# Quantised gated cross-attention with a LUT feed-forward: index spreads in three parts, bias additions tile by tile, another order at the end, and no dummy matmuls in the steady tiles

## The chip, the cores and the metric

One NeuronCore of a Trainium2 chip runs the kernel. The metric is the device time of one execution in microseconds (us), the median of several runs. The profiled execution is a single one; its span is the time from its first to its last recorded instruction.

## The reference, cut to what matters

x has 1024 tokens of 256 values (8 tiles of 128 tokens), the context 1024 keys; there are 16 heads of width 16. Three index matrices pick the weights of the feed-forward from a table of 16 values.

```python
q = fq_sym((layernorm(x) @ Wq + bq) * 0.25)         # int8 grid per token and head
k = fq_sym(ctx @ Wk + bk);  v = fq_sym(ctx @ Wv + bv)  # v: one scale per column
p = fq_unsigned(softmax(q @ k.T))                   # 16 heads x 1024 x 1024
x = x + tanh(g_xattn) * (p @ v @ Wp + bp)
y = layernorm(x)
h = silu(y @ lut[gate_idx].T) * (y @ lut[up_idx].T)  # 688 wide
x = x + tanh(g_ffn) * (h @ lut[down_idx].T)
```

## The kernel before, in words

Each engine has its own instruction stream, written out by hand; semaphores tie them. The main loop runs over 128 *units*, u = 16 t + h: tile t of queries, head h. For one unit PE computes scores of 128 queries by 1024 keys in two matmuls (`scores`, L937), DVE takes the bias of the exponential, the quantisation's largest value, from them (`max_unit`, L773), and ACT writes the quantised exponentials as 16-bit numbers (`exp_unit`, L601). For each pair of units SP issues one DMA transpose of the probabilities (`transpose_probs`, L314), and PE multiplies them with v six units later (`times_v`, L960). There are three pair buffers until unit 34 and six (the "rooms") from there; two or three score buffers in PSUM.

Ahead of the loop: projections of k, q and v, their quantisation, a DMA transpose for each of four blocks of keys (`transpose_keys`, L294), one for each tile of queries (`transpose_q`, L306), two for v (L299). Keys are held as four 16-bit parts: ACT writes two (L562), DVE the third (`second_part`, L726), and POOL repeats it as the fourth (`repeat_lower_part`, L400). PE runs 60 dummy matmuls first (`WARM`, L863).

Decoding the weights of the feed-forward lies beside units 0 to 32. ACT casts the indices to 16 bits (L544); SP writes them to DRAM in another order (`keep_indices`, L319) and then reads each of 16 rows back into 8 partitions (`spread_indices`, L328), in six transfers of 1280 to 1472 KB: the first two ahead of the loop, then one each at units 3, 7, 11 and 15. DVE marks where each index has its value (`mark_places`, L764, two operations for each of 30 pieces), PE picks the table's values with these marks (L1020), ACT stores them (L610), and POOL adds three parts (L443, L445). All SP transfers stand in one queue, in the order of the code.

From tile 2 on the feed-forward of tile t-2 lies beside the units of tile t: a transpose of y (L966), gate and up in six chunks of 128 (`gate_up`, L992), copy and tanh on ACT (L633, L635), three operations for each of three groups on POOL (`gate_times_up`, L469 to L473), `down` (L1001) and the `result` on DVE (L806). The output projection of tile t-1 (L985), its residual (L788), and the normalisation of it (DVE L794 to L801, then nine small steps and yn on POOL, `newton`, L454 to L462) lie there too. In these tiles PE runs six dummy matmuls at h = 0, 4 and 10 (`TOUCH` and `IDLE`, L1059). POOL adds the scaled bias bp to all eight tiles of x in units 0 to 7 (L480). After unit 127 the last work of tiles 6 and 7 follows in the order written at the end of the PE stream.

## Time and profile before

| | |
|---|---|
| median of 3 runs | 327.96 us (326.58 to 329.81) |
| the profiled execution | 325.28 us |
| its span | 323.5 us |
| granted TensorE clock, mean | 0.82 |
| busy share PE / DVE / ACT / POOL | 77% / 73% / 64% / 51% |

A share is an average over very different stages: loading and projecting (0 to 46 us), units 0 to 32 with the decoding (46 to 139 us), the steady tiles (139 to 289 us), and the end (289 to 323.5 us). Each has to be read by itself. A time on the SP queue is that of issuing a transfer, not of the transfer; when it is long, the queue was held.

### The profile page before, as it was taken

How to read it: one execution, taken by the hardware profiler on the slowest of the kernel's cores; microseconds unless marked ns; L12 is line 12 of the kernel's file. 1: busy time of each engine (PE TensorE's matmuls, PEld its weight loads, DVE VectorE, ACT ScalarE, POOL GpSimd, SP SyncE). 2: the span in 40 equal slices, each digit the busy share in tenths (PEclk: the TensorE clock that was granted, in tenths of full speed). 3: DMA queues.
4: the chain of work that ended last, by engine and by line, in shares of the span. 5: the costliest groups of instructions: out<-in, count | busy, mean ns of one | idle time of the engine just before them, and what ended most of it. 6: DMA issues, size and time to landing. Idle time of an engine off the chain costs nothing. (4 is left out here: it accounts for less than half of the span.)

```text
span 323.5 us, 7187 instructions
## 1 busy us (share of the span) xinstructions
PE 248.7 (77%) x2672; PEld 172.7 (53%) x2672; DVE 236.2 (73%) x477; ACT 207.1 (64%) x386; POOL 166.6 (51%) x329
## 2 busy tenths in 40 slices
PE   7994017787418288779989989899999879968595
PEld 7651005554306145547657657657657556647484
DVE  1899637999809499968799799699799788870200
ACT  1355019765606377778789889879979958963112
POOL 1567710889616345594375375465466441354624
PEclk9999555755555555959999999999999979999959
DMA  7859999999988978779999999999999998964000
GB/s 269 269 204 240 202 223 197 205 180 211 223 165 183 190 145 122 98 151 186 195 152 203 220 182 176 227 178 184 247 155 207 204 207 166 191 142 88 18 0 16
DMA packets 166406, 56.79 MB, mean 176 GB/s; under 512 B 161378, under 2 KB 164580, under 8 KB 165604
## 3 DMA queue, kind: packets, MB, share of 16 engines
q1 hardware_dynamic: 164704, 55.15, 89.2%
q10 hardware_dynamic: 1668, 1.18, 1.2%
q8 instruction: 21, 0.34, 0.4%
q14 instruction: 13, 0.11, 0.1%
HBM read 13.85 MB, written 2.11 MB: 49 GB/s over the span
## 5 line engine op out<-in xcount | busy, mean ns | idle before, releaser
L773 DVE TENSOR_SCALAR_CACHE_REDUCE ctxT_sb<-S 128x1024 f16<-128x1024 f32 x128 | 152.8, 1218 | 31.5 <-PE S L937 30.8
L601 ACT ACTIVATE work<-S,ebias 128x1024 uint16<-128x1024 f32 x80 | 88.7, 1111 | 59.9 <-DVE ctxT_sb L773 59.2
L937 PE MATMUL S<-keysT,qT 64*128 64x512 f16 x256 | 57.0, 445 | 42.6 <-DMA qT<-qparts 27.8
L601 ACT ACTIVATE spread<-S,ebias 128x1024 uint16<-128x1024 f32 x48 | 53.1, 1110 | 6.3 <-DVE ctxT_sb L773 6.0
L469 POOL TENSOR_TENSOR vT<-vT 128x256 f32<-128x256 f32 x24 | 17.4, 727 | 57.0 <-ACT vT L633 57.0
L937 PEld LDWEIGHTS S<-keysT,qT 64*128 64x128 f16 x256 | 12.5, 95 | 62.4 <-DMA qT<-qparts 17.7
L764 DVE TENSOR_SCALAR marks<-spread,group_sb 128x1280 bf16<-128x1280 bf16 (+3 forms) x60 | 34.3, 612 | 7.5 <-issue 4.9
L443 POOL TENSOR_TENSOR parts<-parts 128x160 f32<-128x160 f32 (+3 forms) x30 | 15.7, 522 | 29.0 <-ACT parts L610 28.9
L1020 PE MATMUL S<-pickers,marks 128*128 128x48 bf16 (+1 forms) x536 | 25.1, 209 | 4.8 <-DVE marks L764 3.6
L1001 PE MATMUL B<-wd,vT 128*128 128x256 f32 x96 | 27.5, 414 | 1.3 <-POOL vT L473 0.7
L1020 PEld LDWEIGHTS S<-pickers,marks 128*128 128x128 bf16 (+1 forms) x536 | 22.3, 114 | 8.7 <-issue 4.2
L992 PE MATMUL B<-yT,wg 128*128 128x128 f32 x144 | 26.2, 306 | 0.2
L992 PE MATMUL B<-yT,wu 128*128 128x128 f32 x144 | 22.4, 279 | 0.0
L992 PEld LDWEIGHTS B<-yT,wg 128*128 128x128 f32 x144 | 19.6, 198 | 4.6 <-ACT yT L623 1.8
L960 PEld LDWEIGHTS A<-vint,spread 128*128 128x128 f16 x384 | 13.3, 96 | 13.9 <-issue 13.2
L960 PE MATMUL A<-vint,spread 128*128 128x16 f16 x384 | 16.7, 171 | 4.5 <-ACT oT L617 2.4
L1001 PEld LDWEIGHTS B<-wd,vT 128*128 128x128 f32 x96 | 17.2, 198 | 5.4 <-POOL vT L473 1.5
L992 PEld LDWEIGHTS B<-yT,wu 128*128 128x128 f32 x144 | 19.5, 197 | 0.0
L454 POOL TENSOR_SCALAR nt<-rs,var 128x1 f32<-128x1 f32 x24 | 8.2, 340 | 20.2 <-DVE rs L801 18.4
L473 POOL TENSOR_TENSOR vT<-vT 128x256 f32<-128x256 f32 x24 | 17.4, 724 | 2.0
L610 ACT COPY parts<-S 128x480 f32<-128x480 f32 (+3 forms) x30 | 15.2, 507 | 2.7 <-POOL wg L445 1.7
L806 DVE SCALAR_TENSOR_TENSOR x_sb<-B,tg2h,x_sb 128x256 f32<-128x256 f32 x8 | 3.9, 481 | 17.8 <-PE B L1001 17.8
(142 smaller groups left out, 450.7 us busy)
## 6 DMA issues: line engine op xcount, KB each, us to landing
spread<-idx_dram SPq DMA_DIRECT2D x2, 1472.0 KB, 10.1
spread<-idx_dram SPq DMA_DIRECT2D x2, 1376.0 KB, 10.2
spread<-idx_dram SPq DMA_DIRECT2D x2, 1280.0 KB, 9.0
idx_dram<-idx SPq DMA_DIRECT2D x3, 344.0 KB, 8.4
ctxT_sb<-ctxT SPq DMA_DIRECT2D x2, 512.0 KB, 4.6
out<-x_sb SPq DMA_DIRECT2D x8, 128.0 KB, 2.3
x_sb<-x SPq DMA_DIRECT2D x1, 896.0 KB, 13.6
wg<-idx SPq DMA_DIRECT2D x1, 688.0 KB, 7.2
```

The costliest lines, as they stand in the source:

```text
L443: pool.tensor_tensor(part(0), part(0), part(1), ALU.add).then_inc(s["sum_step"], 1)
L469: pool.tensor_tensor(gu[:, 1, :], gu[:, 0, :], gu[:, 1, :], ALU.mult).then_inc(s["gated_ready"], 1)
L473: pool.tensor_tensor(h, h, gu[:, 1, :], ALU.mult).then_inc(s["h_ready"], 1)
L601: nc.scalar.activation(probs[pair_buffer(p)][:, j, :], score_buffer(u)[:, :], ACT.Exp, bias=ebias[u % 3][:, :], scale=-1.0, accum_out=psum ...
L610: nc.scalar.copy(parts[i % 2][0:rows, :, 0:cols], decode_bank(i)[0:rows, 0:3 * PARTS].rearrange("p (e c) -> p e c", e=3)[:, :, 0:cols]).th ...
L764: last = nc.vector.tensor_scalar(target, source, group_sb[:, v:v + 1], None, ALU.is_equal)
L773: nc.vector.tensor_scalar(junk[:, u % 2, :], score_buffer(u)[:, :], math.log(PMAX), None, ALU.add, ALU.min, accum_out=ebias[u % 3][:, :]). ...
L937: last = nc.tensor.matmul(score_buffer(u)[:, c * HALF:(c + 1) * HALF], qT[t % 2][c * R:(c + 1) * R, h, :], keysT[c * R:(c + 1) * R, h, :], ...
L960: last = nc.tensor.matmul(O[:, h * D:(h + 1) * D], probsT[pair_buffer(p)][:, j, i, :].bitcast(fp16), vint[:, i, h * D:(h + 1) * D], start= ...
L992: last = nc.tensor.matmul(bank[:, half + j * P:half + (j + 1) * P], w[:, k, c * P:(c + 1) * P], yT[:, k, :], start=(k == 0), stop=(k == CC ...
L1001: last = nc.tensor.matmul(B[:, 0:C], hT[:, c * P:(c + 1) * P], wd[:, c, :], start=(c == 0), stop=(c == FCH - 1))
L1020: last = nc.tensor.matmul(target, hot[i % HOTS][v][:, first:first + rows], pickers[:, v, :, :], start=(v == 0), stop=(v == VP - 1))
```

## The change

1. **Spreads dealt out.** Each spread is now three transfers: 64 partitions (32 to 95, four of the eight groups of all 16 rows), then 32 partitions (0 to 31) and 32 (96 to 127) for the other four groups of rows 0 to 7 and 8 to 15. The `group` table and the pickers follow (one DVE operation more).
2. **Start.** `WARM` is 36 for 60. The two bias rows are loaded ahead of Wk. The index matrices 1 and 2 are loaded from ACT's queue, behind Wp, not from SP's. SP writes their 16-bit forms to DRAM after the transposes of keys and of q. For key blocks 2 and 3 DVE writes the third and the fourth part itself in two operations, POOL's repeats go, and the transpose waits for DVE. `second_part(3)` stands ahead of the pickers.
3. **Bias additions** of bp at h = 6 of each tile, for that tile.
4. **No dummy matmuls** at h = 0, 4, 10 of tiles 2 to 7; 24 of them once, ahead of the end.
5. **The end.** The probabilities of units 126 and 127 are transposed singly. The attention of the last units and the projection of tile 7 come earlier between the chunks of tile 6; the nine steps of the inverse root, yn and the gating of tile 7 are on DVE; `down` of tile 6 has a bank of its own and is split around the chunks of tile 7.

```diff
-    WARM = 60
+    WARM = 36
-    TOUCH = 6
+    TAIL_TOUCH = 24
...
+        hT_last = spread[0][:, IC - 2 * FCH * P:IC].bitcast(fp32)
...
+        def down_bank(p):
+            return S[0][:, 0:C] if p == NT - 2 else B[:, 0:C]
+        SPREAD_PARTS = ((slice(0, IR), slice(0, VG // 2), P // 4),
+                        (slice(0, IR // 2), slice(VG // 2, VG), 0),
+                        (slice(IR // 2, IR), slice(VG // 2, VG), 3 * P // 4))
...
-            for m in range(1, MATS):
-                sp.dma_start(idx_sb[m], idx[m, :, :]).then_inc(in_idx[m], 16)
             def transpose_keys(b):
-                sp.wait_ge(s["kparts_ready"], b + 1)
+                if b < 2:
+                    sp.wait_ge(s["kparts_ready"], b + 1)
+                else:
+                    sp.wait_ge(s["klo_ready"], b + 1)
...
+            def transpose_last(u):
+                p, j = divmod(u, 2)
+                i = pair_buffer(p)
+                sp.wait_ge(s["probs_ready"], u + 1)
...
+                sp.dma_start_transpose(probsT[i][:, j, :, :], probs[i][:, j, :]).then_inc(s["last_landed"] if j else probsT_landed[i], 16)
...
-                sp.dma_start(spread[m % 2][:, cols], idx_dram[m, :, cols].unsqueeze(1).broadcast_to(
-                    [IR, VG, cols.stop - cols.start])).then_inc(in_spread[m][c], 16)
+                for rows, groups, first in SPREAD_PARTS:
+                    n = rows.stop - rows.start
+                    sp.dma_start(spread[m % 2][first:first + 4 * n, cols], idx_dram[m, rows, cols].unsqueeze(1).broadcast_to(
+                        [n, VG // 2, cols.stop - cols.start])).then_inc(in_spread[m][c], 16)
...
             spread_indices(0, 0)
-            keep_indices(1)
-            keep_indices(2)
             for b in range(KB):
                 transpose_keys(b)
             transpose_q(0)
+            keep_indices(1)
+            keep_indices(2)
...
-                if t == 0 and h < NT:
-                    pool.tensor_tensor(x_sb[:, h, :], x_sb[:, h, :], bp_sb[:, :], ALU.add).then_inc(s["xbias_ready"], 1)
+                if h == XBIAS:
+                    pool.tensor_tensor(x_sb[:, t, :], x_sb[:, t, :], bp_sb[:, :], ALU.add).then_inc(s["xbias_ready"], 1)
...
-            act.dma_start(wkv_sb[:, :, 0:C], Wkv.rearrange("(k p) n -> p k n", p=P)[:, :, 0:C]).then_inc(s["in_wk"], 16)
             act.dma_start(bias_row[:, 0:C], bkv[0:C].rearrange("(o n) -> o n", o=1)).then_inc(s["in_bias"], 16)
             act.dma_start(bias_row[:, C:2 * C], bq.rearrange("(o n) -> o n", o=1)).then_inc(s["in_bias"], 16)
+            act.dma_start(wkv_sb[:, :, 0:C], Wkv.rearrange("(k p) n -> p k n", p=P)[:, :, 0:C]).then_inc(s["in_wk"], 16)
...
+            for m in range(1, MATS):
+                act.dma_start(idx_sb[m], idx[m, :, :]).then_inc(in_idx[m], 16)
...
+                    for j in range(2):
+                        last = nc.vector.tensor_tensor(k[:, j, :, 2:4, :], z[:, j, :, :].unsqueeze(2).broadcast_to([P, H, 2, D]),
+                                                       k[:, j, :, 0:2, :], ALU.subtract)
...
+            def invert_std2(p):
+                dve.wait_ge(s["magic_ready"], p + 1)
+                n = 0
+                for i in range(3):
+                    a, b = rs[i], rs[i + 1]
+                    chain(nc.vector.tensor_scalar(nt1[:, :], a[:, :], a[:, 0:1], var2[:, 0:1], ALU.mult, ALU.mult), "last_newton", n + 1)
+                    chain(nc.vector.tensor_scalar(nt2[:, :], nt1[:, :], -0.5, 1.5, ALU.mult, ALU.add), "last_newton", n + 2)
+                    chain(nc.vector.tensor_scalar(b[:, :], a[:, :], nt2[:, 0:1], None, ALU.mult), "last_newton", n + 3)
+                    n += 3
+                dve.wait_ge(s["yT_ready"], p)
+                nc.vector.tensor_scalar(yn[:, :], x_sb[:, p, :], mv2[:, 0:1], rs[3][:, 0:1], ALU.subtract, ALU.mult).then_inc(s["yn_ready"], 1)
+
+            def gate_times_up(p, g):
+                n = FG * p + g
+                gu, h = gate_and_up[n % 2], hT_last[:, g * GU_W:(g + 1) * GU_W]
+                dve.wait_ge(s["gate_up_stored"], n + 1)
+                chain(nc.vector.tensor_tensor(gu[:, 1, :], gu[:, 0, :], gu[:, 1, :], ALU.mult), "last_gated", g + 1)
+                dve.wait_ge(s["tanh_ready"], n + 1)
+                nc.vector.scalar_tensor_tensor(h, h, 1.0, gu[:, 1, :], ALU.add, ALU.mult).then_inc(s["last_h_ready"], 1)
...
-                if t and h == RESID + 1:
+                if t and h == (RESID + 1 if t < NT - 1 else RESID):
...
-                if t >= 2 and h in IDLE:
-                    for i in range(TOUCH):
-                        nc.tensor.matmul(AT[:, 0:P], identb[:, :], identb[:, :], start=True, stop=True)
...
+            last = NT - 1
+            for u in (NU - LAG, NU - LAG + 1):
+                times_v(u)
+            keep_warm(AT, TAIL_TOUCH)
+            transpose_y(last - 1)
+            pe.wait_ge(s["yT_stored"], last)
+            pe.wait_ge(s["probs_ready"], NU - 2)
+            for c in range(FB):
+                gate_up(last - 1, c, S[0][:, 0:2 * GU_W])
+            for u in range(NU - LAG + 2, NU):
+                times_v(u)
...
+            down(last - 1, range(2 * FB))
+            transpose_y(last)
+            pe.wait_ge(s["yT_stored"], NT)
+            for c in range(FCH):
+                gate_up(last, c, S[c // FB][:, 2 * GU_W:4 * GU_W])
+                if c == FB - 1:
+                    down(last - 1, range(2 * FB, FCH))
+            pe.wait_ge(s["x1_ready"], NT)
+            down(last, range(FCH))
```

SP's queue at the start, before: `idx_dram<-idx` are the writes of the 16-bit indices, `spread<-idx_dram` the spreads, `keysT<-work` the transposes of the keys.

```order
L288 DMA x_sb<-x 128x7x256
L290 DMA wu<-idx 128x1376
L290 DMA wd<-idx 128x1376
L319 DMA idx_dram<-idx 128x1376
L328 DMA spread<-idx_dram 128x1x5120
L319 DMA idx_dram<-idx 128x1376 x2
L294 DMA_TRANSPOSE keysT<-work 128x16x128 x4
L306 DMA_TRANSPOSE qT<-qparts 128x16x128
L328 DMA spread<-idx_dram 128x1x5888
```

The same place in SP's queue of the changed kernel:

```order
L300 DMA x_sb<-x 128x7x256
L340 DMA idx_dram<-idx 128x1376
L350 DMA spread<-idx_dram 64x1x5120
L350 DMA spread<-idx_dram 32x1x5120 x2
L307 DMA_TRANSPOSE keysT<-work 128x16x128 x4
L319 DMA_TRANSPOSE qT<-qparts 128x16x128
L340 DMA idx_dram<-idx 128x1376 x2
L350 DMA spread<-idx_dram 64x1x5888
L350 DMA spread<-idx_dram 32x1x5888 x2
```

The loads of two index matrices have left this queue, their two writes to DRAM now stand behind the five transposes, and each spread is three transfers.

PE near the end, before: L992 is gate or up of one chunk of tile 6, L960 the product with v, `L966` with onorm the transpose of tile 7's attention output, L985 its output projection, L1001 `down` of tile 6, `L966` with yn the transpose of y of tile 7.

```order
L992 MATMUL S<-yT,wg 128x128 x2
L992 MATMUL S<-yT,wu 128x128 x2
L960 MATMUL A<-vint,work 128x16 x8
L960 MATMUL A<-vint,ctxT_sb 128x16 x16
L966 MATMUL A<-ident,onorm 128x128 x2
L992 MATMUL S<-yT,wg 128x128 x2
L992 MATMUL S<-yT,wu 128x128 x2
L992 MATMUL S<-yT,wg 128x128 x2
L992 MATMUL S<-yT,wu 128x128 x2
L985 MATMUL B<-wp_sb,oT 128x256 x2
L1001 MATMUL B<-wd,vT 128x256 x6
L966 MATMUL A<-ident,yn 128x128 x2
```

The same place in the changed kernel, behind the product with v of unit 127 (L1051, L1025, L1044 and L1063 are the lines for the same four kinds):

```order
L1051 MATMUL S<-yT,wg 128x128 x2
L1051 MATMUL S<-yT,wu 128x128 x2
L1025 MATMUL A<-ident,onorm 128x128 x2
L1051 MATMUL S<-yT,wg 128x128 x2
L1051 MATMUL S<-yT,wu 128x128 x2
L1044 MATMUL B<-wp_sb,oT 128x256 x2
L1051 MATMUL S<-yT,wg 128x128 x2
L1051 MATMUL S<-yT,wu 128x128 x2
L1051 MATMUL S<-yT,wg 128x128 x2
L1051 MATMUL S<-yT,wu 128x128 x2
L1063 MATMUL S<-wd,vT 128x256 x4
L1025 MATMUL A<-ident,yn 128x128 x2
```

Ahead of these rows stand four of tile 6's six chunks before (with the first row's), and two now. So the product of unit 127 now stands behind two chunks, not four, the projection of tile 7 behind four, not six, and two of the six matmuls of `down` have moved behind the transpose of yn.

## Rows read from the trace of the kernel before

**Rows 1.** Windows by stage: length, busy time of each engine, clock, DMA share, GB/s.

```profile
core 0: us, PE busy (x) PEld busy (x) DVE busy (x) ACT busy (x) POOL busy (x), PEclk, DMA share, GB/s
0.00:45.80 45.80, 26.25 (x145) 17.60 (x145) 28.59 (x68) 13.11 (x18) 23.49 (x60) 0.84 0.87 235
45.80:139.10 93.30, 61.12 (x865) 39.94 (x863) 75.74 (x144) 57.70 (x110) 48.85 (x86) 0.55 0.97 175
189.20:239.30 50.10, 46.53 (x509) 31.81 (x507) 44.21 (x90) 43.71 (x83) 27.47 (x54) 1.00 1.10 196
289.20:323.50 34.30, 23.52 (x178) 20.32 (x178) 3.69 (x13) 8.46 (x19) 16.50 (x32) 0.90 0.19 41
```

**Rows 2.** Waits of the whole span: total us, times, longest us.

```profile
PE S L937 <- DMA qT<-qparts: 27.8, 2, 16.9
...
DVE marks L764 <- issue: 4.9, 1, 4.9
```

**Rows 3.** Timeline of the start: dummies, DVE's last step ahead of the loop, unit 0.

```profile
1.93 5.96 PE L863 MATMUL S<-identb 128*128 128x128 bf16 x60 [1.93 <-POOL ident L367]
...
37.48 0.15 DVE L845 TENSOR_SCALAR tg2h<-tg 128x1 f32<-128x1 f32 x1
...
45.83 1.22 DVE L773 TENSOR_SCALAR_CACHE_REDUCE ctxT_sb<-S 128x1024 f16<-128x1024 f32 x1 [8.21 <-PE S L937]
```

**Rows 4.** Timeline of SP's queue: start, time that issuing held SP.

```profile
22.08 0.54 SPq L328 DMA_DIRECT2D spread<-idx_dram  x1
22.66 7.27 SPq L319 DMA_DIRECT2D idx_dram<-idx  x2
29.97 10.67 SPq L294 DMA_TRANSPOSE keysT<-work  x4
...
52.30 2.05 SPq L314 DMA_TRANSPOSE work<-work  x1
...
60.47 6.79 SPq L314 DMA_TRANSPOSE zq_both<-work  x1
...
71.80 8.12 SPq L314 DMA_TRANSPOSE ctxT_sb<-work  x1
...
83.65 8.01 SPq L314 DMA_TRANSPOSE work<-work  x1
...
101.46 7.54 SPq L314 DMA_TRANSPOSE zq_both<-work  x1
```

**Rows 5.** Groups of DVE in 45.8 to 139.1: busy us, mean ns, idle before.

```profile
L773 DVE TENSOR_SCALAR_CACHE_REDUCE ctxT_sb<-S 128x1024 f16<-128x1024 f32 x34 | 41.2, 1214 | 17.9 <-PE S L937 17.8
L764 DVE TENSOR_SCALAR marks<-spread,group_sb 128x1280 bf16<-128x1280 bf16 (+3 forms) x60 | 34.3, 612 | 7.5 <-issue 4.9 <-PE S L1020 2.5
```

**Rows 6.** Timeline of PE around one of 18 groups of dummies.

```profile
197.15 0.50 PE L1059 MATMUL A<-identb 128*128 128x128 bf16 x6
197.58 0.39 PE L937 MATMUL S<-keysT,qT 64*128 64x512 f16 x2
```

**Rows 7.** Timeline of the end.

```profile
291.60 0.41 PE L966 MATMUL A<-ident,yn 128*128 128x128 f32 x2 [2.85 <-issue]
292.47 0.71 PE L992 MATMUL S<-yT,wg 128*128 128x128 f32 x4 [0.46 <-ACT yT L623]
...
300.22 1.03 PE L985 MATMUL B<-wp_sb,oT 128*128 128x256 f32 x4
...
302.86 0.15 DVE L801 TENSOR_SCALAR rs<-bits 128x1 int32<-128x1 int32 x1
303.13 0.34 POOL L454 TENSOR_SCALAR nt<-rs,var 128x1 f32<-128x1 f32 x1
...
307.63 0.69 PE L966 MATMUL A<-ident,yn 128*128 128x128 f32 x2 [2.95 <-POOL yn L462]
...
317.80 0.73 POOL L469 TENSOR_TENSOR vT<-vT 128x256 f32<-128x256 f32 x1
...
319.75 1.13 PE L1001 MATMUL B<-wd,vT 128*128 128x256 f32 x4 [0.73 <-POOL vT L473]
320.92 0.48 DVE L806 SCALAR_TENSOR_TENSOR x_sb<-B,tg2h,x_sb 128x256 f32<-128x256 f32 x1 [15.72 <-PE B L1001]
```

**Rows 8.** Windows of the chunks of tile 7, either side of the clock's rise.

```profile
307.50:314.30 6.80, 6.21 (x28) 5.81 (x29) 0.00 (x0) 1.37 (x3) 1.11 (x3) 0.50 0.00 0
314.30:318.00 3.70, 3.69 (x29) 3.23 (x28) 0.00 (x0) 1.92 (x4) 2.78 (x6) 1.00 0.00 0
```

More of the change, by code:

```diff
@@ L285, in _ @@
             sp.dma_start(idx_sb[0], idx[0, :, :]).then_inc(in_idx[0], 16)
-            sp.dma_start(entry[:, :], lut.unsqueeze(0).broadcast_to([IR, VG, VP])).then_inc(s["in_entry"], 16)
+            for rows, groups, first in SPREAD_PARTS:
+                sp.dma_start(entry[first:first + 4 * (rows.stop - rows.start), :], lut[groups, :].unsqueeze(0).broadcast_to(
+                    [rows.stop - rows.start, VG // 2, VP])).then_inc(s["in_entry"], 16)
             sp.dma_start(group_sb[:, :], group).then_inc(s["in_entry"], 16)
             sp.dma_start(x_sb[:, 1:NT, :], x.rearrange("(t p) c -> p t c", p=P)[:, 1:NT, :]).then_inc(s["in_x"], 16)
-            for m in range(1, MATS):
-                sp.dma_start(idx_sb[m], idx[m, :, :]).then_inc(in_idx[m], 16)
             def transpose_keys(b):
-                sp.wait_ge(s["kparts_ready"], b + 1)
+                if b < 2:
+                    sp.wait_ge(s["kparts_ready"], b + 1)
+                else:
+                    sp.wait_ge(s["klo_ready"], b + 1)
                 sp.dma_start_transpose(keysT[:, :, b * P:(b + 1) * P].bitcast(u16),
@@ L327, in spread_indices @@
                 cols = slice(0, HEAD_COLS[m]) if c == 0 else slice(HEAD_COLS[m], IC)
-                sp.dma_start(spread[m % 2][:, cols], idx_dram[m, :, cols].unsqueeze(1).broadcast_to(
-                    [IR, VG, cols.stop - cols.start])).then_inc(in_spread[m][c], 16)
+                for rows, groups, first in SPREAD_PARTS:
+                    n = rows.stop - rows.start
+                    sp.dma_start(spread[m % 2][first:first + 4 * n, cols], idx_dram[m, rows, cols].unsqueeze(1).broadcast_to(
+                        [n, VG // 2, cols.stop - cols.start])).then_inc(in_spread[m][c], 16)
             def store(t):
@@ L346, in _ @@
                 t, h = divmod(u, H)
-                if u % 2:
+                if u >= NU - 2:
+                    transpose_last(u)
+                elif u % 2:
                     transpose_probs(u // 2)
@@ L661, in _ @@
             store_yT(NT - 2)
-            for g in range(FG):
+            store_gate_up(NT - 2, 0, S[0][:, 0:2 * GU_W])
+            store_oT(NT - 1)
+            for g in range(1, FG):
                 store_gate_up(NT - 2, g, S[g][:, 0:2 * GU_W])
-                if g == 1:
-                    store_oT(NT - 1)
             store_yT(NT - 1)
@@ L699, in make_pickers @@
                 dve.wait_ge(s["consts"], 5)
-                dve.wait_ge(s["in_entry"], 32)
-                chain(nc.vector.tensor_reduce(same_row[:, :], ident[:, :].rearrange("p (r v) -> p r v", r=IR), AX.X, ALU.add), "entry_step", 1)
+                dve.wait_ge(s["in_entry"], 16 * (len(SPREAD_PARTS) + 1))
+                nc.vector.tensor_reduce(same_part[:, :], ident[:, :].rearrange("p (r v) -> p r v", v=VG // 2), AX.X, ALU.add).then_inc(s["entry_step"], 1)
                 chain(nc.vector.tensor_copy(entry_hi[:, :, 0], entry[:, :]), "entry_step", 2)
@@ L706, in make_pickers @@
                 chain(nc.vector.tensor_copy(entry_hi[:, :, 2], entry_rest[:, :, 1]), "entry_step", 6)
+                both = same_part[:, :].rearrange("p (h q c) -> p h q c", h=2, q=2)
+                chain(nc.vector.tensor_tensor(same_row[:, :].rearrange("p (h c) -> p h c", h=2), both[:, :, 0, :], both[:, :, 1, :],
+                                              ALU.add), "entry_step", 7)
                 nc.vector.tensor_tensor(pickers[:, :, :, :].rearrange("p v e r -> p (v e) r"),
@@ L855, in _ @@
             guess_rstd2(NT - 1, 1)
+            invert_std2(NT - 1)
+            gate_times_up(NT - 1, 0)
             result(NT - 2)
+            gate_times_up(NT - 1, 1)
+            gate_times_up(NT - 1, 2)
             result(NT - 1)
@@ L998, in down @@
                 for c in chunks:
-                    if c % FB == 0:
+                    if c % FB == 0 and p < NT - 1:
                         pe.wait_ge(s["h_ready"], FG * p + c // FB + 1)
-                    last = nc.tensor.matmul(B[:, 0:C], hT[:, c * P:(c + 1) * P], wd[:, c, :], start=(c == 0), stop=(c == FCH - 1))
+                    elif c % FB == 0:
+                        pe.wait_ge(s["last_h_ready"], c // FB + 1)
+                    h = hT if p < NT - 1 else hT_last
+                    last = nc.tensor.matmul(down_bank(p), h[:, c * P:(c + 1) * P], wd[:, c, :], start=(c == 0), stop=(c == FCH - 1))
                 if FCH - 1 in chunks:
@@ L1118 @@
     rows_of_16 = lambda i: i.reshape(-1, 16, i.shape[1]).transpose(1, 0, 2).reshape(128, -1)
+    p = np.arange(128)
+    group = p % 4 + 4 * (p // 32 % 3 == 0)
     arrays = {
@@ L1134 @@
                          rows_of_16(a["L0_ffn_down_idx"])]),
-        "group": np.stack([np.arange(128) % 8, np.arange(128) % 8 + 8], axis=1).astype(np.float32),
+        "group": np.stack([group, group + 8], axis=1).astype(np.float32),
     }
```

76 lines of the change are left out of this document (35 added, 41 removed).

## The prediction

> **What bounds the kernel now.** I read the windows by stage first [rows 1]. No engine fills the span, but the four stages differ. In the start (0 to 45.8 us) DVE, the busiest on the way to the first unit, works 28.6 us; in the stage with the decoding (45.8 to 139.1) DVE is busy 75.7 of 93.3 us while the DMA share is 0.97; in a pair of steady tiles PE has 46.5 of 50.1 us, DVE 44.2, ACT 43.7 and the DMA engines over 1.0; in the end, 34.3 us long, nobody but PE works much and PE only two thirds. Then the waits [rows 2]: PE waited 27.8 us for two transposes of q, once for 16.9 us ahead of unit 0 and once for 10.9 ahead of unit 16. So a DMA queue sets both. The SP queue says why [rows 4]. The transposes of the keys could not be issued before 29.97, since two writes to DRAM held SP from 22.66, and of the ordinary 2.05 us that issuing a transpose takes, the one behind a spread takes 6.8 to 8.1 us: four such rows. In the decoding stage DVE's idle time of 17.6 us is put to scores that come late (17.8) and to marks that wait (7.5, of which 4.9 in one piece, for the last spread) [rows 5, 2]. In the steady tiles the reader is to see four resources within a tenth of each other, and in the end a chain through all engines, one step at a time [rows 7].
>
> All sums are made against the profiled execution (325.28 us, 323.5 of it span); the median of the runs shown, 327.96, is 2.7 higher, which I add at the end.
>
> **The start: 5 us.** Unit 0 starts on DVE at 45.83, having waited 8.2 us; DVE's own work ahead of it ended at 37.63 [rows 3]. Now the four key transposes no longer stand behind the two writes: the first may be issued behind the spread, at about 24 instead of 29.97, the last when DVE has written its parts. At 2.5 us each (10.67 for four) and as much for q they land some 6 us earlier, at about 39, when DVE becomes the last: its list grows by some 1.3 us for the wider parts of two blocks, 1.5 us of waiting that the pickers had filled, and a small step, 37.6 + 3 = 40.6. Against that, 24 dummies less free PE 24 x 0.1 = 2.4 us earlier [rows 3], of which about 1 reaches DVE. So unit 0 comes at about 40.7 for 45.8: 5 us. The bounds: 0, if the transposes stay where they are, since x, the indices and the first spread fill the DMA engines anyway; 8.2, if DVE gets no longer. POOL's repeats cost nothing before or after, since SP waited for the queue, not for them. The two index loads on ACT's queue have the same engines to run on; I take them at nothing, with up to 2 us of the start either way.
>
> **The decoding stage: 10 us.** The spreads are read into SBUF as before, byte for byte; only which partitions one transfer writes is new. A transpose behind a spread holds SP for (6.79 + 8.12 + 8.01 + 7.54) - 4 x 2.05 = 22.3 us more than usual, 5.6 us for each spread [rows 4]. If the spreads ran at twice the speed, half would go, 11 us on this chain, and with it the wait for q of unit 16 and the late marks. DVE idles 17.6 us here, so at most that can be won. POOL's eight additions in units 0 to 7 leave the stage too; I count nothing for it, since POOL works only 48.9 of the 93.3 us. But DVE's 75.7 us stay and the DMA engines remain almost as loaded, so two nearly full resources will still wait for each other. I take 10, between 0 (the spread is as slow as before) and 17.6.
> A rule speaks for it: the Trainium skill, "SBUF — State Buffer", section "Door 1: The DMA port swizzle", has four neighbouring partitions share a port, and partitions 32 apart too. Rows of eight partitions in step then use half of the ports at a time, and 32 to 95 use all. No row shows ports; by it the spread would take half its time, the 11 us above.
> Another speaks against it: "DMA: Bandwidth & Descriptors", section "Why a DMA increments its semaphore by 16 and not by 1", gives a transfer the largest divisor up to 16 of its outer sizes as its number of engines, the lowest-numbered ones. A transfer of 8 rows would have 8 engines, and both of these the same 8, which then carry 12 of 16 shares. That is the third rival.
>
> **The steady tiles: 3 us.** One group of six dummies takes 197.58 - 197.15 = 0.43 us of PE [rows 6], 18 groups 7.7. Without them PE has 46.5 - 6 x 0.43 = 43.9 us of work in two tiles, just below DVE's 44.2 [rows 1]. So PE stops being the fullest, and DVE, ACT and the DMA engines take over: of the 1.3 us a tile I take 0.5, for six tiles 3 us, between 0 and 7.7. The bias additions, 0.7 us of POOL at h = 6, lie beside 27 of 50 us that POOL works; their residual comes five units later. The granted clock is 1.00 in these tiles [rows 1], that is 2.4 GHz, and PE is 93% busy there, 88% without the dummies. I expect it to stay.
>
> **The end: 9.5 us.** From 289.2 to 323.5 the chain is [rows 7]: y of tile 6 transposed at 291.60, four chunks, products with v, projection at 300.22, residual and root seed until 303.01, nine steps and yn on POOL until 307.63, six chunks of tile 7, three POOL steps from 317.80, `down`, and the result at 320.92. The terms:
> - The seed of tile 6's root comes a unit (50.1 / 32 = 1.57 us) earlier, so y is transposed 1.5 us earlier. The 24 dummies stand in what PE waits there (2.85).
> - The product of unit 127 no longer stands behind the third and fourth chunk, and the projection behind four chunks, not six. A chunk, eight matmuls as recorded, is 8 x 3.7 / 29 = 1.0 [rows 8]. The transposes of the last pair must still land, so of two chunks, 2.0, and half a transpose, 1.3, I count 2.5 beside the first term: 4.0 for both, in which the projection starts at about 296.2.
> - Nine steps and yn: 307.63 - 303.01 = 4.6 on POOL; on DVE nine at about 0.19 (0.15 and the hand-over) and 0.4 make 2.1. Gain 2.5.
> - The chunks of tile 7: before, in 307.5 to 314.3, at clock 0.50 (1.2 GHz), 28 matmuls in 6.2 us, against 29 in 3.7 at 1.00 [rows 8]. PE fell after its wait for yn. Now the four chunks of `down` and two chunks fill most of this wait, so the clock should hold: gain 2.5 to 3. Two chunks of `down` (two of the six; two took 1.13 at 319.75, nearer 0.9 in a stream) now stand among them: -0.9. Together 1.9.
> - The gating of the last group: 317.80 to 319.75 on POOL, 1.95; two DVE operations of under 0.48 make about 0.85. Gain 1.1.
> Sum 4.0 + 2.5 + 1.9 + 1.1 = 9.5; bounds 5, if the clock falls again and the landing sets the first term, and 11.
>
> **Sum.** 5 + 10 + 3 + 9.5 = 27.5; 325.3 - 27.5 = 297.8, and with 2.7 for the median 300.5. I say 300.
>
> **The rivals.**
> 1. *The spreads are as slow as before*, since reading them from DRAM, not writing them, sets their speed. For it: the source rows are the same, and GB/s in this stage is 175 on average, which no row splits. Against it: the start moves 235 GB/s with plain loads [rows 1]. Then the 10 us of the stage go, only the earlier start, the tiles and the end are left: 328 - 17.5 = 310.5.
> 2. *The start gives nothing*: transposes are hidden behind loads anyway, and the spread of matrix 0 lands as late. 328 - 22.5 = 305.5.
> 3. *Eight engines carry the dealt transfers*, at the old speed a share. A hold of 5.6 + 2.05 = 7.6 us becomes 7.6 x 12/8 = 11.4, 3.8 more for each of four: the stage loses 15 instead of winning 10, and 328 - 27.5 + 25 = 325.5. With full ports, as in the first rule of the Trainium skill, and 12 of 16 shares, as in its second, a spread would take 12/16 of the old time, between forecast and rival 1.
> 4. *The clock falls in the steady tiles*, slower than before: without dummies a stretch in which PE waits might drop it to 0.50. The price from rows 8 and 1: a matmul at half clock takes 1.7 times (6.21 for 28, 3.69 for 29), so 22 us of PE a tile become 37, 12 us over its 25. From about 2.3 of the six tiles at half clock on it eats the 27.5; with all six it would be 300 + 72 = 372, with three 336. Against it: PE stays 88% busy.
>
> **How the numbers follow.** The forecast has 0.6, rival 1 0.17, rival 2 0.1, rival 3 0.09, rival 4 0.04. The range reaches from 291 (15 in the decoding stage, 5 in the tiles) to 313 (rival 1 with 2.5 for the spread of runs). A measurement tells about 1% (3.3 us) from no change. Faster by more: forecast, rivals 1 and 2 and two thirds of 3: 0.93; within: the rest of 3, 0.03; slower: rival 4, 0.04.
>
> **What the trace would show.** Right: keys' transposes issued at about 24, unit 0 on DVE at 40 to 42; holds behind spreads of 4 to 5 us; no wait of PE for q over 3 us but the first; unit 33 at about 124; tiles of 24.5 us at clock 1.00; an end of about 25 us from the last unit, with the chunks of tile 7 in 4 us. Wrong: holds of 7 us or more (rivals 1 and 3), unit 0 after 44 (rival 2), clock 0.50 between tiles 3 and 7 (rival 4), or tiles still of 25 us.

## The result, and the profile after

The changed kernel takes 313.45 us (median of 4 runs, 311.11 to 314.67), the one before 328.88 beside it: ratio 0.952, 95% interval 0.943 to 0.961. A second measurement gave 0.952 again (0.946 to 0.958). So it is faster, by 15 us where 28 were forecast, and the time lies just above the range of 291 to 313. Ratios and their intervals leave out runs that lie over 1.5% above the fastest of the same kernel. The profiled execution took 312.98 us (span 310.9) for 325.28 (323.5): 12.6 us of span to find.

The windows by stage of the kernel after (columns as in [rows 1]; the second ends about 1 us after unit 33 starts, as before):

```profile
0.00:44.48 44.48, 26.43 (x121) 16.75 (x121) 29.20 (x72) 13.21 (x18) 23.62 (x58) 0.86 0.88 231
44.48:133.80 89.32, 57.87 (x859) 38.20 (x857) 74.40 (x144) 57.25 (x109) 43.91 (x80) 0.60 0.95 189
189.20:239.30 50.10, 44.63 (x458) 29.84 (x457) 42.91 (x87) 42.35 (x81) 27.76 (x54) 0.97 1.05 193
282.90:310.90 28.00, 22.34 (x208) 19.76 (x206) 9.68 (x31) 9.59 (x21) 7.48 (x13) 1.00 0.25 52
```

Against [rows 1], PE has 1.9 us less to do in a pair of tiles and DVE 1.3 less in the decoding stage, yet the DMA share is as high (0.95). Only the last window is very different. For exact lengths I use the starts of single units on VectorE: unit 0 at 45.83 before and 44.48 after, unit 32 at 136.77 and 131.78, unit 127 at 288.07 and 282.87. So the start gave 1.4 us, units 0 to 32 gave 3.6, units 32 to 127 gave 0.2, and the end, 35.4 and 28.0 long, 7.4.

The start, in the timeline of PE and DVE after (compare [rows 3]):

```profile
1.94 4.02 PE L919 MATMUL S<-identb 128*128 128x128 bf16 x36 [1.94 <-POOL ident L391]
7.28 3.75 PE L926 MATMUL A<-wkv_sb,ctxT_sb 128*128 128x256 f32 x8 [1.32 <-DMA wkv_sb<-Wkv]
...
39.27 0.15 DVE L897 TENSOR_SCALAR tg2h<-tg 128x1 f32<-128x1 f32 x1
44.48 1.23 DVE L805 TENSOR_SCALAR_CACHE_REDUCE ctxT_sb<-S 128x1024 f16<-128x1024 f32 x1 [5.06 <-PE S L993]
```

DVE is done at 39.4 and waits 5 us for scores. The reason is in SP's queue (start, time that issuing held SP; compare [rows 4]):

```profile
22.52 2.07 SPq L350 DMA_DIRECT2D spread<-idx_dram  x3
24.63 14.55 SPq L307 DMA_TRANSPOSE keysT<-work  x4
39.22 2.01 SPq L319 DMA_TRANSPOSE qT<-qparts  x1
...
56.24 2.76 SPq L350 DMA_DIRECT2D spread<-idx_dram  x3
59.12 6.39 SPq L327 DMA_TRANSPOSE zq_both<-work  x1
...
68.01 2.03 SPq L350 DMA_DIRECT2D spread<-idx_dram  x3
70.14 6.76 SPq L327 DMA_TRANSPOSE ctxT_sb<-work  x1
...
79.28 2.17 SPq L350 DMA_DIRECT2D spread<-idx_dram  x3
81.54 6.30 SPq L327 DMA_TRANSPOSE work<-work  x1
87.89 2.02 SPq L319 DMA_TRANSPOSE qT<-qparts  x1
...
94.82 2.55 SPq L350 DMA_DIRECT2D spread<-idx_dram  x3
97.47 6.70 SPq L327 DMA_TRANSPOSE zq_both<-work  x1
```

The keys' transposes are issued at 24.63, as forecast, but hold SP for 14.55 us, not 10.67: the first spread is ahead of them. The first of the four alone takes 6.67 us of this. Further down a hold (the time that issuing the transpose behind a spread takes) is 6.3 to 6.8 us where it was 6.8 to 8.1. That is not the forecast 4 to 5; and the issues, three for one, take 2.0 to 2.8 where one took 1.1 to 1.4. The transpose of q 1 at 87.89 stands behind such a hold. The waits after:

```profile
PE S L993 <- DMA qT<-qparts: 24.2, 2, 14.3
...
DVE marks L796 <- issue: 3.8, 1, 3.8
```

They were 27.8 and 4.9 [rows 2]: the same two waits, little shorter. DVE's idle time just ahead of `max_unit` in this stage went from 17.9 to 13.2 us [rows 5]:

```profile
L805 DVE TENSOR_SCALAR_CACHE_REDUCE ctxT_sb<-S 128x1024 f16<-128x1024 f32 x34 | 41.2, 1215 | 13.2 <-PE S L993 13.2
```

The end, in the timeline after (compare [rows 7]):

```profile
284.15 1.50 PE L919 MATMUL A<-identb 128*128 128x128 bf16 x24
...
285.49 0.39 PE L1025 MATMUL A<-ident,yn 128*128 128x128 f32 x2
...
290.10 0.36 PE L1019 MATMUL A<-vint,ctxT_sb 128*128 128x16 f16 x8 [0.81 <-DMA ctxT_sb<-work]
...
292.40 1.03 PE L1044 MATMUL B<-wp_sb,oT 128*128 128x256 f32 x4
...
297.47 0.50 DVE L846 TENSOR_SCALAR yn<-x_sb,mv,rs 128x256 f32<-128x256 f32 x1
298.02 0.20 PEld L1025 LDWEIGHTS A<-ident,yn 128*128 128x128 f32 x2 [1.48 <-DVE yn L846]
...
305.25 2.96 PE L1063 MATMUL B<-wd,spread 128*128 128x256 f32 x12
...
306.06 0.43 DVE L852 TENSOR_TENSOR vT<-vT 128x256 f32<-128x256 f32 x1 [0.83 <-ACT vT L656]
...
308.24 0.48 DVE L858 SCALAR_TENSOR_TENSOR x_sb<-B,tg2h,x_sb 128x256 f32<-128x256 f32 x1 [1.22 <-PE B L1063]
```

Step by step from unit 127: to the projection 12.2 us before and 9.5 after; from there to the transpose of yn 7.4 and 5.6; to the last gating 10.2 and 8.0; from it to the result 3.1 and 2.2. The gains are 2.6, 1.8, 2.1 and 0.9 us, 7.4 in all.

### The profile page after: what moved, and what is told of

Same layout as the page of the kernel before. It is cut to its first block and busy times, and to the rows that moved or that the text cites. A ratio compares the mean times of both kernels' runs of the same rounds, so it can differ in the third digit from the quotient of the medians.

```text
span 310.9 us, 6994 instructions
## 1 busy us (share of the span) xinstructions
PE 240.5 (77%) x2564; PEld 164.9 (53%) x2564; DVE 240.6 (77%) x496; ACT 207.0 (67%) x386; POOL 157.6 (51%) x308
## 5 line engine op out<-in xcount | busy, mean ns | idle before, releaser
L805 DVE TENSOR_SCALAR_CACHE_REDUCE ctxT_sb<-S 128x1024 f16<-128x1024 f32 x128 | 152.6, 1218 | 26.1 <-PE S L993 25.5
L993 PE MATMUL S<-keysT,qT 64*128 64x512 f16 x256 | 56.9, 444 | 42.6 <-DMA qT<-qparts 24.2
L493 POOL TENSOR_TENSOR vT<-vT 128x256 f32<-128x256 f32 x21 | 15.3, 730 | 47.2 <-ACT vT L656 47.2
L796 DVE TENSOR_SCALAR marks<-spread,group_sb 128x1280 bf16<-128x1280 bf16 (+3 forms) x60 | 33.3, 597 | 6.4 <-issue 3.8
L1051 PE MATMUL B<-yT,wg 128*128 128x128 f32 x144 | 25.7, 302 | 0.2
L1051 PE MATMUL B<-yT,wu 128*128 128x128 f32 x144 | 22.4, 279 | 0.0
L1063 PE MATMUL B<-wd,vT 128*128 128x256 f32 x72 | 22.0, 431 | 0.0
L1051 PEld LDWEIGHTS B<-yT,wg 128*128 128x128 f32 x144 | 19.2, 194 | 4.7 <-ACT yT L644 1.8
L1051 PEld LDWEIGHTS B<-yT,wu 128*128 128x128 f32 x144 | 19.4, 196 | 0.0
L478 POOL TENSOR_SCALAR nt<-rs,var 128x1 f32<-128x1 f32 x21 | 7.2, 342 | 18.6 <-DVE rs L832 17.1
L497 POOL TENSOR_TENSOR vT<-vT 128x256 f32<-128x256 f32 x21 | 15.3, 726 | 1.8
L622 ACT ACTIVATION_READ_ACCUMULATOR work<-S,ebias 128x1 f32 x80 | 15.7, 196 | 0.0
L1063 PEld LDWEIGHTS B<-wd,vT 128*128 128x128 f32 x72 | 13.2, 204 | 2.5 <-issue 1.4
```

What stands on the lines that cost most here:

```text
L493: pool.tensor_tensor(gu[:, 1, :], gu[:, 0, :], gu[:, 1, :], ALU.mult).then_inc(s["gated_ready"], 1)
L497: pool.tensor_tensor(h, h, gu[:, 1, :], ALU.mult).then_inc(s["h_ready"], 1)
L622: nc.scalar.activation(probs[pair_buffer(p)][:, j, :], score_buffer(u)[:, :], ACT.Exp, bias=ebias[u % 3][:, :], scale=-1.0, accum_out=psum ...
L796: last = nc.vector.tensor_scalar(target, source, group_sb[:, v:v + 1], None, ALU.is_equal)
L805: nc.vector.tensor_scalar(junk[:, u % 2, :], score_buffer(u)[:, :], math.log(PMAX), None, ALU.add, ALU.min, accum_out=ebias[u % 3][:, :]). ...
L993: last = nc.tensor.matmul(score_buffer(u)[:, c * HALF:(c + 1) * HALF], qT[t % 2][c * R:(c + 1) * R, h, :], keysT[c * R:(c + 1) * R, h, :], ...
```

## The experiments

Results are ratios to the kernel before, measured beside it, with the 95% interval; 1% is 3.3 us. Unit starts are from each kernel's own profiled execution.

### Each part of the change alone, on the kernel before

The change was cut into the new end (point 5, with the 24 dummies ahead of it), the dealt spreads (point 1), the new start (point 2), and the dummies of the steady tiles (point 4). The bias additions (point 3) were not taken alone, so what they give is not shown.

```diff
# the part without dummies, in whole
-                if t >= 2 and h in IDLE:
-                    for i in range(TOUCH):
-                        nc.tensor.matmul(AT[:, 0:P], identb[:, :], identb[:, :], start=True, stop=True)
```

> The kernel before, with the new end alone (last pair transposed in halves, 24 warming matmuls ahead of the end, the layer norm and the products of the last tile on VectorE, down of tile 6 in pieces). Theory: the gain is made almost only in the end, 7 to 8 of the 12.6 us of span, so the ratio to before is 0.975 to 0.98 (about 320 us). Rival (the four parts feed each other, so the end gains only because the stages ahead of it ended earlier or the clock came up): below 4 us, ratio above 0.988.

Measured 0.973 (0.967 to 0.979), 318.3 us: 9.0 us, and 28.1 us from unit 127 to the end for 35.4. The theory holds: the end is 7.3 us shorter, and the ratio is just beyond its range.

> The kernel before, with the dealt spreads alone (each spread in three transfers, the group table and the pickers to match). Theory: the packets of a spread take half their time, but the two transfers of 32 partitions ride on 8 of the 16 queue engines and three issues cost the SP queue 1.2 us more, so the ratio is 0.995 to 1.005 (within 1.5 us). Rival as predicted blind (the stage wins 10 us): ratio about 0.97. Rival 2 (the three issues and the half-used engines cost more than the packets win): 1.005 to 1.02.

0.984 (0.978 to 0.990): 5.4 us. My theory of nothing fell, and so did 0.97.

> The kernel before, with the new start alone (36 warming matmuls for 60, keys' weights third in ACT's queue, indices 1 and 2 loaded from ACT's queue and stored behind the key transposes, lower parts of keys 2 and 3 on VectorE, pickers last). Theory: unit 0 starts 1 to 2 us earlier and the decoding stage another 1 to 3 us since two index stores leave the head of the queue: ratio 0.985 to 0.995. Rival (start gives nothing or costs, because the clock rises 4 us later and the keys' weights land 2 us later): 0.998 to 1.005. Rival (as predicted blind, 5 us at the start): 0.985 or below.

0.987 (0.982 to 0.993): 3.9 us, with unit 0 at 43.9, 1.9 us earlier. Both lie in the theory's ranges.

> The kernel before, without the 18 dummy matmuls of each steady tile, and nothing else. Theory: TensorE isn't what sets a steady tile of 25 us, so the ratio is 0.997 to 1.003. Rival as predicted blind (3 us): 0.99. Rival (the dummies hold the clock, which falls without them): above 1.01, with a granted clock under 0.9 in the steady tiles.

0.997 (0.993 to 1.000), as the theory said. 18 dummies a tile are worth 1.3 us in all, 2.4 at the end of the interval. The four add up to 19.6 us, against 14 to 15 for all together; with 2 us of uncertainty on each this is no contradiction, and I make nothing of it.

### One part undone, or one order changed, in the changed kernel

> The changed kernel once more, as the mark for the three runs beside it. Theory (the four parts add up, less what they share): the parts alone gave 9.0, 5.4, 3.9 and 1.3 us, 19.6 in sum; the changed kernel was 14 to 15 below before. I expect a ratio of 0.950 to 0.957 again. Rival (the first measurement was low by chance, the parts add up in full): 0.940.

0.952 (0.946 to 0.958).

> The changed kernel with each spread in one transfer again, as before. Theory after the part alone (5.4 us): 3 to 5 us slower than the changed kernel. Rival (in the changed kernel the end of the queue's hold is what counts, and the holds behind a spread are 6.3 to 6.8 with dealt and 6.8 to 8.1 with single ones, less 1.2 for two more issues): within 1.5 us of the changed kernel.

0.967 (0.962 to 0.973): 5 us slower than the changed kernel, as the theory said.

The next kernel leaves the spreads of matrices 1 and 2 out and reads the places of matrix 0 in their stead:

```diff
-                if u in SPREADS:
-                    spread_indices(*SPREADS[u])
...
-                indices = spread[m % 2]
+                indices = spread[0]
```

> The changed kernel without the four spreads of matrices 1 and 2: their weights are decoded from the places of matrix 0 instead, with the same work on VectorE, TensorE and GpSimd. Theory (the holds behind spreads set the decoding stage): four holds of 4.5 us beyond the ordinary one and four issues of 2.3 us go, 27 us of the SP queue, of which at least 8 us shows in the time: unit 32 at 122 us or earlier for 131.8, ratio to before 0.93 or lower. Rival (VectorE with its 64 of 79 busy us and the half-speed TensorE set it): 3 us or less, unit 32 after 128.

0.922 (0.917 to 0.927), 10 us faster than the changed kernel; unit 32 starts at 122.1. The stage of units 0 to 32 is 79.7 us long there, of which DVE works 74:

```profile
42.40:122.10 79.70, 55.91 (x849) 37.22 (x847) 73.95 (x143) 55.50 (x106) 46.73 (x84) 0.63 0.72 136
```

The theory held. Dealt spreads still cost 8 us of this stage and 10 us of the time. Counted from single spreads (the run above), taking all four away is worth 10.6 us of the stage (90.3 to 79.7) and 15 us of the time (0.967 to 0.922). So the 10 us that I forecast for spreads at half their time are nearly all that the stage gains when they are gone.

```diff
-            spread_indices(0, 0)
             for b in range(KB):
                 transpose_keys(b)
             transpose_q(0)
+            spread_indices(0, 0)
```

> The changed kernel with the transposes of the keys and of q 0 ahead of the first spread on the SP queue. Theory (unit 0 waits for a queue that is in order, with the 7 us of the spread ahead of five transposes): unit 0 starts at 39.5 to 41 for 44.5, and of these 4 us at least 2 are left at unit 32, since the first marks are needed only behind unit 1. Rival (the spread lands 8 us later and the marks behind unit 1 give all of it back): unit 32 within 1 us of 131.8.

Unit 0 at 38.9 for 44.5 or 45.3, which shows what held it, but unit 16 at 92.7 and unit 32 at 131.8, as in the changed kernel. The ratio, 0.945 (0.940 to 0.951), is about 2 us better, less than the intervals tell. The rival was right: the stage gave it back.

### What the queue and the steady tiles are limited by

> The changed kernel with the four dealt spreads of matrices 1 and 2 issued from ScalarE's queue at the same units, so that SP's queue holds transposes alone. Theory (what a spread costs is mostly its place in an order: the transposes of the probabilities stand behind it for 4.5 us and behind its three issues for 2.3): 5 to 10 us faster than the changed kernel (10 was had by leaving the spreads out), ratio to before 0.925 to 0.937. Rival (the engines' time is what the spread takes, so a transpose is as late on another queue): within 2 us of the changed kernel, 0.945 to 0.957. Rival (ScalarE pays 2.3 us for each issue and is then itself late): slower than the changed kernel.

Far off. The eight runs took from 314 to 336 us, six of them above 327; the median is 334.5. The two fastest, 313.7 and 317.8, alone make 0.964 (0.956 to 0.973), and even they are no faster than the changed kernel, so the theory fell either way. The only profile is of an execution of 334.2 us, in which unit 32 starts at 155.1. In it a transpose on SP's queue was held while a spread on ScalarE's was under way:

```profile
97.77 17.94 SPq L319 DMA_TRANSPOSE qT<-qparts  x1
```

The spread issued at 92.11 landed at 115.9, 23.8 us later, where those of the changed kernel take 9 to 10. My cause "its place in an order" was wrong in this form: two queues were no better than one, and mostly worse. That the two held each other up fits their times in this one profile; what the two fastest runs did was not traced.

> The changed kernel with 60 warming matmuls and the keys' weights first in ScalarE's queue, as before. Theory (unit 0 waits for the SP queue, whose first spread waits for the indices, not for TensorE): the clock rises at 5 to 7 us instead of 10 to 11, VectorE's own work ends 1 to 2 us earlier, and unit 0 and the time stay within 1 us of the changed kernel (0.949 to 0.955). Rival (the slow first projection sets the start): unit 0 at 42 to 43, 1.5 to 2 us faster.

0.950 (0.945 to 0.955), unit 0 at 43.7, though the clock rose at 4.6 us and not at 11. The theory holds for the time. Its middle step does not: VectorE's own work ended at 39.2, no earlier than the 38.8 and 39.4 of the two profiles of the changed kernel.

The next kernel transposes only the first half of each pair from unit 32 on and leaves the second out.

> The changed kernel with only the first half of each pair of probabilities transposed from unit 32 on (the second head of a pair is multiplied with stale rows). Theory (a steady tile of 25 us is set by the DMA transposes, eight of about 2.4 us and one of q): tiles of 22 to 24 us, 6 to 15 us faster than the changed kernel over six tiles. Rival (the chain scores, maximum, exponential on VectorE and ScalarE, about 1.57 us a unit, sets it): tiles of 25 us, within 2 us of the changed kernel.

0.940 (0.935 to 0.945): 3 to 4 us are left of 6 to 15. An undisturbed tile takes 24.2 us, as in the changed kernel, so the transposes don't set it. Units 32 to 112 took 124.7 us for 126.5, and the gain lies in units 64 to 80, 24.2 us for 26.9: in this run the clock stayed at 1.00 there, and in the changed kernel it did not (more on this below).

> The kernel before with 36 dummy matmuls in a steady tile instead of 18. Theory (TensorE has slack of its own in these tiles, which is why leaving 18 out gained only 1.3 us, 0.3% and within the noise): TensorE gets 7.7 us more to do in six tiles and 2 us or less of it show, ratio 0.997 to 1.006. Rival (TensorE was just at its bound before, so that less work gains nothing but more costs in full): 1.015 to 1.024.

1.010 (1.005 to 1.015): 3.2 us, between theory and rival. The tile from unit 80 to 96 takes 24.2 us with none, 24.6 with 18 and 25.3 with 36 dummies.

### Orders of the SP queue, and two ways to deal

```diff
+                if u == 11:
+                    transpose_q(1)
                 if u in SPREADS:
                     spread_indices(*SPREADS[u])
                 n = queries_at(u - 8)
-                if n is not None:
+                if n is not None and n > 1:
```

> The changed kernel with the transpose of q 1 issued ahead of the spread (2, 0) instead of behind it and behind the pair that follows (it is ready at 79.0, the spread is issued at 81.2, the transpose at 89.7, and unit 16 stands still from 84 to 94). Theory (the decoding stage is set by this place in the queue's order, and not by the speed of a spread): unit 16 starts 6 to 8 us after unit 15 instead of 12, and at least 3 us are left at unit 32 and in the time: ratio 0.93 to 0.942. Rival (the spread then lands later and the marks or the next pair give it back): 0.948 or above, unit 32 within 1.5 us of 132 to 133.

The wait of unit 16 went (5.7 us from unit 15 to 16 for 11 to 12). But units 0 to 32 took 86.9 us, where it was 87.3 and 88.0, and the ratio is 0.946 (0.940 to 0.951), between theory and rival. The timelines of SP and DVE in this run show where the wait went:

```profile
79.65 3.54 SPq L319 DMA_TRANSPOSE qT<-qparts  x1
83.28 2.04 SPq L350 DMA_DIRECT2D spread<-idx_dram  x3
85.43 5.95 SPq L327 DMA_TRANSPOSE work<-work  x1
91.48 3.13 SPq L327 DMA_TRANSPOSE ctxT_sb<-work  x1
94.70 2.05 SPq L350 DMA_DIRECT2D spread<-idx_dram  x3
...
102.97 0.88 DVE L798 TENSOR_SCALAR marks<-spread,group_sb 128x1024 bf16<-128x1024 bf16 x2 [8.85 <-issue]
```

SP issues without a pause; what stood for q now stands for the last spread, 8.85 us, four units later ("issue" hides the releaser; the transfer landed at 102.9).

> The changed kernel with q 1 ahead of spread (2, 0), the keys and q 0 ahead of the first spread, 60 warming matmuls and the keys' weights first in ScalarE's queue. Theory (three repairs of orders that gave 3 to 5, 1 to 2 and 0 to 1 us): ratio 0.922 to 0.938, 302 to 307 us. Rival (what is won in front is lost in the decoding stage, as q3 gave back 5 of 6 us by unit 16): no better than q 1 alone.

0.936 (0.932 to 0.940), 306.4 us: unit 0 at 38.5, unit 32 at 128.6. The ratio lies in the theory's range, 3 us better than with q 1 alone.

> As the run with q 1 ahead of spread (2, 0), but with each spread in one transfer. Theory (dealing saves 1.1 us of the hold behind each of four spreads and gives half of it back in issues): 1 to 3 us slower than with dealt spreads. Rival (with q 1 out of the way the hold hides behind VectorE's work): within 1 us. Rival (dealing is worth its 5 us whatever the order): 4 to 6 us.

0.960 (0.954 to 0.967), 4.8 us slower than with dealt ones. My theory was wrong and the second rival right: dealing is worth its 5 us in either order.

> The changed kernel with the partitions 0 to 31 and 96 to 127 dealt as sixteen rows of two groups instead of eight rows of four, so that each of the three transfers is counted by 16 queue engines instead of 16, 8 and 8. Theory (what limits a packet is how many partitions in step share a port, and the two small transfers now meet on half of the ports): the packets of the first transfer stay at 385 to 441 ns, those of the other two take about twice that, the hold behind a spread stays at 6.2 to 6.8 us and the time within 1.5 us of the changed kernel. Rival (the eight lowest engines with 12 of 16 shares set the spread): all packets at 385 to 441 ns, holds of 5 to 5.5 us, and 2 us or more faster.

0.946 (0.940 to 0.951), about 2 us better than the changed kernel, which is within the intervals; holds of 6.3 to 6.9 us, as the theory said. The packets of 10,240 bytes took 516 ns in the median, where the changed kernel has 386 and single spreads 767. Both ways to deal the small transfers, eight packets in flight or sixteen slower ones, come to the same hold.

> The run with all orders mended, and the last spread (2, 1) issued behind the pair of units 12 and 13 instead of behind the pair of units 14 and 15. In the runs with q 1 ahead the wait of unit 16 went, and VectorE waited 9 us at unit 20 for this last spread instead. Theory (the SP queue is full from 24 to 107 us, and what counts is the sum of what it must do before the last spread has landed): one transpose of 3 us fewer stands ahead of it, so the wait at unit 20 shortens by about 3 us, and at unit 32 0 to 2 us of it are left; ratio 0.930 to 0.938. Rival (it was the order alone): 3 us or more faster, ratio 0.927 or below.

> As the run beside it, but with the last spread directly behind spread (2, 0). Theory (a full queue): the wait at unit 20 is gone, but the pair of units 12 and 13 is transposed 9 us later and the products with v behind it wait instead: unit 32 within 2 us of 128.6, ratio 0.930 to 0.942. Rival (order alone): 4 us or more faster, below 0.925.

0.926 (0.922 to 0.931), 304.9 us, and 0.937 (0.932 to 0.942). The first is the fastest kernel of this study, 8 to 9 us below the changed one; its interval ends just where that of the run with all orders begins (0.931 and 0.932), and moving the spread one step further took the gain back. The first ratio lies in the rival's range and its interval reaches the theory's; the wait at unit 20 was 6.4 us for 9.1, as the theory had it. So the two are not told apart. The ratio of the second fits the theory, but 5.1 us of the wait were left, and unit 32 came at 131.0, 2.4 us after 128.6. Units 0 to 32 took 88.3 us (in a profiled execution 10 us over the median) and 91.0: no order of this queue got below 86.9.

## Why the prediction put the gain too high

The direction and most of the end were right. The terms of the decoding stage, the start, the steady tiles and the end came out 7, 2, 3 and 2 us too large.

**The decoding stage, 10 forecast, 3 measured.** Seven profiled kernels with single spreads (the one before, the parts without dealing, the one with 36 dummies, and the two with single spreads again) need 90.3 to 91.9 us from unit 0 to 32 (mean 91.2), seven with dealt ones and the old order of the first spread 86.9 to 90.2 (mean 88.0). The step that failed is "If the spreads ran at twice the speed, half would go": the packets got faster, the spread as a whole hardly did.

The median packet of 10,240 bytes took 386 ns for 767, and on this the trace agrees with the Trainium skill, "SBUF — State Buffer", section "Door 1: The DMA port swizzle". The mean over all packets of the four spreads in the loop fell less, from 767 to 543 ns. But a whole spread, from the start of its first packet to the end of its last, takes 6.9 us with three transfers and 7.4 with one, and from issue to landing 9.2 and 9.9 (the same fourteen kernels, four spreads in each). The trace shows why: with one transfer about 16 packets are under way at any time until the last microsecond; with three, in the six of these kernels that have eight-row transfers, it is 16 for the first 2 to 3 us and about 8 for the 4 us that follow. The two small transfers run on fewer engines. Their semaphore says the same: 9 updates for each small transfer and 16 for the large one, 34 together, where three transfers of 16 rows give 48. Here too the trace agrees with the rule that the prediction weighed (the Trainium skill, "DMA: Bandwidth & Descriptors", section "Why a DMA increments its semaphore by 16 and not by 1"): eight engines for eight rows, with one update each, and one more from the issuing sequencer at once. These single updates come at 24.3 and 25.0 for the first spread, ahead of all the others (from 26.1 on). That both small transfers have the same eight engines, which then carry 12 of 16 shares, is that rule's; no row names an engine, but eight packets under way, and not sixteen, fit it.

For SP this makes 9.0 us from the issue of a spread to the end of the transpose behind it, where it is 9.6 with one transfer (means over the same kernels, 28 spreads each). In the profiled pair the hold shrinks from 7.6 to 6.5 us and the issues grow from 1.2 to 2.4; with the pauses between the two, 9.8 become 9.0. 0.6 us for each of the four spreads makes 2.5 of the 3.2 measured. The prediction named this case in half a sentence, "12/16 of the old time, between forecast and rival 1", gave it neither a chance nor a time, and counted no price for the issues. Worked out, it would have been 12/16 of 5.6, which is 4.2, a gain of 1.4 a spread less 1.2 for the issues. That is nearer to the measured 0.6 than the 2.5 a spread that the forecast took, but it would have been luck in part: the spread took 0.93 of its old time, not 12/16. Why the mean packet stayed so far above the median is not shown.

The second error was the ceiling. I took DVE's 17.6 idle us as what could be won. Leaving the four spreads out altogether is worth 10.6 us of this stage, counted from single ones. The forecast of 10 asked for nearly all of it.

**The start, 5 forecast, 3 measured.** The transposes were issued at 24.6 as forecast, but the price of 2.5 us each left out the first one's hold behind the spread: 14.55 us for four, not 10.7. The run with the keys ahead of the spread shows it (unit 0 at 38.9). In the profiled pair the gain was 1.4; over the profiled kernels unit 0 starts at 45.5 to 47.7 with the old start and at 42.0 to 45.3 with the new one in this order, 3 us apart in the mean. The run with 60 dummies shows no cost of the later rise of the clock (0.950 and 0.952).

**The steady tiles, 3 forecast, about 0 measured.** An undisturbed tile (units 80 to 96) is 24.2 us for 24.6, 0.4 a tile, near the 0.5 forecast. But it is given back in tile 4. The step that failed is that the clock would stay because PE is 88% busy without the dummies. The windows of PE after, and of the same stretch before:

```profile
192.40:202.40 10.00, 7.38 (x86) 1.00 1.17 196
202.40:205.80 3.40, 3.40 (x23) 0.50 1.20 271
...
198.50:208.50 10.00, 8.79 (x102) 1.00 1.21 192
208.50:211.90 3.40, 3.38 (x25) 1.00 1.18 267
```

The 88% was a mean over two tiles; over these 10 us PE was busy 74%, and then the clock fell to 0.50 (1.2 GHz) for 3.4 us. With the dummies PE was 88% busy there and the clock stayed at 1.00. Units 64 to 80 then take 26.9 us for 25.2. Between units 56 and 80 the clock fell in 13 of 15 profiled kernels without the dummies and in one of the five with them. Elsewhere in the steady tiles it fell in both: after at 257.0 for 6.8 us, and before, with its dummies, at 263.1 for 3.4. So rival 4 was at work, in short stretches and not over whole tiles. That the fall at this place comes from the missing dummies is what the counts suggest; no run put dummies back here alone. And the dummies are not the whole of it. In the last 3.4 us ahead of the fall PE was busy 1.73 us and stood 1.67 us for a transpose of probabilities; at the same place before it was busy 2.79 us and stood 0.61 for the same transpose. The part without dummies alone has the fall too, at 209.5, behind a wait of 1.75 us. With half of the transposes, and no dummies either, PE was busy 90% from 194 to 204 and the clock stayed.

**The end, 9.5 forecast, 7.4 measured (9.0 alone, in the time).** The mechanisms hold: the clock stayed at 1.00 and DVE replaced POOL. By step: 4.0 forecast and 2.6 measured up to the projection, since PE waits for the transposes of the last two units until 290.10 (the bound I had named); 2.5 and 1.8 for the nine steps, which take 0.25 us each with the hand-over, not 0.19; 1.9 and 2.1 for the chunks; 1.1 and 0.9 for the gating. The clock does not always hold, though: in the second profile of the same kernel it fell at 290.1 for 3.4 us, and the end took 29.8 us for 28.0. Of the 15 profiled kernels with the new end two show this.

**The rivals.** Rival 1's time (310.5) came nearer than mine. The spreads as a whole were almost as slow as before, but not for its reason: the source rows are the same and the median packet took half, so reading them is not what sets a packet's speed. Rival 2 did not happen, though its sign did (unit 0 after 44): the new start alone is worth 3.9 us. Rival 3's eight engines were real, its "old speed a share" was not. What is left open: the timed runs put 5 us on dealing where the decoding stage shows 3.2. Both kernels with the new start, single spreads and no dummies had longer falls of the clock between units 56 and 80 (14 and 7 us for 3.4) than their partners; whether that belongs to dealing or to where the stage happens to end wasn't tried.

## What to carry to other kernels

Where one in-order queue is always full, price a faster transfer from issue to the end of what stands behind it, with its extra issues, and bound the gain by a kernel without the transfer before crediting it with the idle time of another engine. A wait removed from such a queue turns up at the next thing that it serves, as here from q 1 to the last spread. An engine freed of 1.3 us of filler in a tile gained 0.4 of them here, and a busy share averaged over tiles hid a stretch in which it then waited and lost its clock.

## What the runs showed of the hardware

- Transposes on SP's queue with spreads on ScalarE's: times of 314 to 336 us for one kernel, where all in one queue gives 309 to 315, and in the profiled execution (334.2 us) one issue held for 17.94 us and a spread that took 23.8 us to land.
- A transfer of eight rows by four partitions gave 9 semaphore updates, one of sixteen rows 16; behind the large transfer the two small ones had about 8 packets under way where the others have 16.
- In the profiled pair a DMA transpose issued behind a spread of 1280 to 1472 KB held SP for 6.3 to 8.1 us, where an ordinary one holds it for 2.05.
- The first projection at clock 0.50 took 3.75 us for 1.95; the rise at 11.2 instead of 7.1 us left no trace in the time.
